# POOL makes the first pass's gate codes, with a reordered up stage and product maximum

**Profile.** One profiled execution on the slowest core, in us unless ns is written; L12 is line 12 of the kernel. 1 busy time (PEld: TensorE's weight loads), 2 busy tenths in 40 slices (PEclk: granted clock), 3 DMA queues, 4 the chain that ended last, 5 costly groups with the idle time before them and its releaser, 6 DMA issues.

```text
span 1000.9 us, 13508 instructions
## 1 busy us (share of the span) xinstructions
PE 901.5 (90%) x4904; PEld 487.6 (49%) x4904; DVE 647.9 (65%) x739; ACT 451.1 (45%) x474; POOL 4.0 (0%) x17
## 2 busy tenths in 40 slices
PE   6999998999999999999999999970019999999998
PEld 5999993444444444444444444430004444444443
DVE  0355778746556555367787879679967788766511
ACT  1112341343334333488888884218865444444100
POOL 0000000000000000000000000000000000000000
PEclk9999999999999999999999999995559999999999
DMA  8998864323352222589999635999987799978221
GB/s 281 375 379 299 296 213 158 126 95 126 126 224 108 100 104 94 221 304 373 381 356 350 246 130 200 393 422 381 418 345 259 281 342 349 346 280 327 84 84 63
DMA packets 68054, 251.23 MB, mean 251 GB/s; under 512 B 6002, under 2 KB 6002, under 8 KB 68018
## 3 DMA queue, kind: packets, MB, share of 16 engines
q1 hardware_dynamic: 58642, 200.30, 55.0%
q10 hardware_dynamic: 9376, 50.48, 12.3%
HBM read 177.09 MB, written 73.66 MB: 251 GB/s over the span
## 4 chain that ended last, share of the span: by engine, by line
PE 76%; DMA 9%; DVE 7%; ACT 3%; issue 3%; DVEq 0%; POOL 0%; SPq 0%; ACTq 0%; POOLq 0%
PE bank L679 13%; PE bank L678 13%; PE bank L677 13%; PE bank L627 11%; PE bank L718 6%; PE bank L719 6%; PE bank L720 6%; DMA back_ring<-product_scratch 4%; DMA up_ring<-up_scratch 4%; DVE act_codes L1030 2%; PE wt_bank L638 1%; ACT umag L580 1%; PE bank L615 1%; DMA x_ring<-in_x_dram 1%; PE bias_bank L719 1%
## 5 line engine op out<-in xcount | busy, mean ns | idle before, releaser
L501 ACT ACTIVATE stage<-bank 128x512 f32<-128x512 f32 x192 | 110.0, 593 | 208.7 <-PE bank L679 157.4
L718 PE MATMUL bank<-wt_down,o_even 128*128 128x512 f16 x192 | 73.9, 385 | 76.9 <-DVE o_even L1100 76.9
L677 PE MATMUL bank<-xq_head,wt_gate 128*128 (+1 forms) x336 | 127.9, 381 | 4.3 <-DVE xq_head L878 4.3
L679 PE MATMUL bank<-xq_head,wt_gate 128*128 (+1 forms) x336 | 128.1, 381 | 0.0
L678 PE MATMUL bank<-xq_head,wt_gate 128*128 (+1 forms) x336 | 128.0, 381 | 0.0
L677 PE MATMUL bank<-xq_head,wt_up 128*128 x336 | 127.3, 379 | 0.0
L678 PE MATMUL bank<-xq_head,wt_up 128*128 x336 | 127.3, 379 | 0.0
L679 PE MATMUL bank<-xq_head,wt_up 128*128 x336 | 127.3, 379 | 0.0
L891 DVE TENSOR_REDUCE tile_max<-stage 128x1 f32<-128x1536 f32 (+1 forms) x62 | 108.4, 1748 | 25.4 <-ACT stage L501 25.4
L627 PE MATMUL bank<-xt,w_ring 128*128 128x128 f32 x1024 | 121.7, 278 | 2.2 <-ACT xt L454 2.2
L627 PEld LDWEIGHTS bank<-xt,w_ring 128*128 128x128 f32 x1024 | 118.9, 195 | 2.4 <-ACT xt L454 2.4
(11 more groups left out here) (152 smaller groups left out, 1311.6 us busy)
## 6 DMA issues: line engine op xcount, KB each, us to landing
w_ring<-in_L_cond_W_dram SPq DMA_DIRECT2D x32, 1024.0 KB, 7.4
gate_scratch<-stage ACTq DMA_DIRECT2D x32, 768.0 KB, 3.3
gate_ring<-gate_scratch SPq DMA_DIRECT2D x32, 768.0 KB, 6.9
up_scratch<-stage ACTq DMA_DIRECT2D x32, 768.0 KB, 7.1
up_again<-up_scratch SPq DMA_DIRECT2D x32, 768.0 KB, 5.5
gate_again<-gate_scratch SPq DMA_DIRECT2D x32, 768.0 KB, 7.2
up_ring<-up_scratch SPq DMA_DIRECT2D x30, 768.0 KB, 9.7
product_scratch<-prod_ring SPq DMA_DIRECT2D x19, 768.0 KB, 5.6
```

Source lines behind the costliest of these rows:

```text
L501: nc.scalar.activation(stage[:, q % 2, n % PIECE_TILES, :], psum[n % BANKS][:, :], ACT.Copy)\
L677: nc.tensor.matmul(bank[:, :], w_hi, x_hi, start=(k == 0), stop=False)
L679: mm = nc.tensor.matmul(bank[:, :], w_lo, x_hi, start=False, stop=(k == KH - 1))
L718: nc.tensor.matmul(bank, o_hi, wt_down[:, 0, k, :], start=(k == 0), stop=False)
```

**Starting point.**

| what | value |
|---|---|
| median of 3 runs | 1001.27 us (1000.76 to 1002.22) |
| the profiled execution: its own time, its span | 1002.87 us, 1000.9 us |
| mean granted clock of TensorE | 0.959 of full speed |
| busy: PE, DVE, ACT, POOL | 901.5, 647.9, 451.1, 4.0 us |
| ACT gate codes, 32 of 128x1536 | 50.2 us, 1572 ns each |
| DVE product maximum, 32 of 128x1536 | 54.5 us, 1753 ns each |

**Task.**

```python
def act_qdq(x):                       # 16 bits, one scale for the tensor
    scale = max(max(abs(x)) / 32767, 1e-12)
    return clip(round(x / scale), -32768, 32767) * scale

c    = einsum('bsd,bdh->bsh', x, W[cat]) + b[cat][:, None, :]
xq   = act_qdq(c)
up   = act_qdq(xq @ dequant(w_up).T)            # (32, 128, 1536)
gate = act_qdq(xq @ dequant(w_gate).T)
sig  = clip(round(sigmoid(gate) * 65536), 0, 65535) / 65536
gate = act_qdq(gate * sig)
o    = act_qdq(gate * up)
out  = x + o @ dequant(w_down).T                # 4-bit weights, blocks of 32
```

**Patch.** In the up stage, POOL makes the gate codes (`gate_code`), in a loop of its own that runs up to two pieces ahead. ACT makes the magnitude of every third piece, DVE that of the others, one piece ahead of its use. DVE's first-pass steps are placed tile by tile and not piece by piece, each behind the piece maximum, and `PASS2` is spread otherwise. In the product maximum, pieces 0 and 1 come last and stay in `up_ring`, from which the first two up codes are made with no reload; the first two gate pieces are loaded into ring slots that come free before that. The first piece of the down stage is coded and multiplied in thirds, and `k_y` is made after it.

```diff
@@ -32,8 +32,9 @@
 SPILLED = 19
 KEPT = PIECES - SPILLED
 AHEAD = 6
-PASS2 = {5: (0, 0, 2, 5), 6: (5, 4, 4, 4), 7: (4, 3, 1, 0)}
+PASS2 = {5: (0, 0, 3, 4), 6: (4, 4, 4, 4), 7: (4, 4, 1, 0)}
 MSLOTS = 4
+ACT_MAG = 3
 ACT_QMAX = 32767.0
...
@@ -106,10 +107,10 @@
         o_even = place("o_even", 96 * K, [Q, 2, PIECE_TILES, CHUNK], f16)
         o_odd_head = place("o_odd_head", R + 44 * K, [Q // 2, 2, PIECE_TILES, CHUNK], f16)
         o_odd_tail = place("o_odd_tail", 0, [Q // 2, 2, PIECE_TILES, CHUNK], f16)
-        up_again = place("up_again", R, [2, PIECE], f32)
-        gate_again = place("gate_again", R + 12 * K, [2, PIECE], f32)
-        ocode = place("ocode", R + 24 * K, [2, PIECE], i16)
-        sgn = place("sgn", R + 30 * K, [2, PIECE], i16)
+        gate_odd = place("gate_odd", R, [PIECE], f32)
+        ocode = place("ocode", R + 6 * K, [2, PIECE], i16)
+        sgn = place("sgn", R + 12 * K, [2, PIECE], i16)
+        gate_even = place("gate_even", R + 30 * K, [PIECE], f32)
         x_res = place("x_res", R + 36 * K, [2, H], f32)
         y_out = place("y_out", R + 40 * K, [2, H], f32)
...
+        def max_piece(k):
+
+            return (k - 2) % PIECES if k < 2 else k if k < PIECES - 2 else k - PIECES + 2
+
+        def up_again(q):
+
+            return up_ring[:, up_slot(PIECES - 4 + q % 2), :]
+
+        def gate_again(q):
+
+            return (gate_odd if q % 2 else gate_even)[:, :]
...
+        def mag_by_act(j):
+
+            return j % ACT_MAG == 0
+
+        def mags_to(j):
+
+            return sum(mag_by_act(i) == mag_by_act(j) for i in range(j + 1))
...
@@ -362,29 +385,32 @@
                 sp.dma_start(back_ring[:, back_slot(k), :], piece_rows(prod_dram, k)).then_inc(back_in[back_slot(k)], 16)
-            for n in range(PIECES - 2):
-                if n < AHEAD:
-                    sp.wait_ge(act_made, PIECES - AHEAD + n + 1)
+            for p in range(PIECES - 2):
+                n = max_piece(p + 2)
+                if p < AHEAD:
+                    sp.wait_ge(act_made, PIECES - AHEAD + p + 1)
                 else:
-                    sp.wait_ge(umag_made, 2 + n - AHEAD + 1)
+                    sp.wait_ge(umag_made, 2 + p - AHEAD + 1)
                 sp.wait_ge(stage_out[n % Q % 2], stored(n, 1))
-                sp.dma_start(up_ring[:, up_slot(n), :], piece_rows(up_dram, n)).then_inc(up_in[up_slot(n)], 16)
-
+                sp.dma_start(up_ring[:, up_slot(p), :], piece_rows(up_dram, n)).then_inc(up_in[up_slot(p)], 16)
+
+
+            def load_gate_again(n, q):
+                sp.dma_start(gate_again(q), piece_rows(gate_dram, n)).then_inc(gate_again_in[q % 2], 16)
             def load_again(n, q):
-                sp.dma_start(up_again[:, q % 2, :], piece_rows(up_dram, n)).then_inc(up_again_in[q % 2], 16)
-                sp.dma_start(gate_again[:, q % 2, :], piece_rows(gate_dram, n)).then_inc(gate_again_in[q % 2], 16)
+                sp.dma_start(up_again(q), piece_rows(up_dram, n)).then_inc(up_again_in[q % 2], 16)
+                load_gate_again(n, q)
             def load_x(b, r):
                 sp.dma_start(x_res[:, r % 2, :], x_flat[bass.ds(b, 1), :, :].rearrange("a s d -> (a s) d"))\
                     .then_inc(xres_in[r % 2], 16)
             for n in range(2):
+                sp.wait_ge(umag_made, PIECES - AHEAD + n + 1)
+                load_gate_again(n, n)
+            for n in range(2):
                 sp.wait_ge(stage_out[n], 16 * PIECES)
-            sp.wait_ge(umag_made, PIECES - 1)
-            load_again(0, 0)
-            sp.wait_ge(umag_made, PIECES)
-            load_again(1, 1)
             for q in range(2):
                 load_x(q, q)
...
@@ -436,7 +462,20 @@
                 pool.wait_ge(part_max, which + 1)
                 nc.gpsimd.partition_all_reduce(am[which], pm[which], P, RMAX).then_inc(all_max, 1)
-            for which in range(PROD + 1):
+            def gate_code(j):
+                pool.wait_ge(scale_ready, R_GATE)
+                pool.wait_ge(gate_in[j % RING], 16 * (j // RING) + 16)
+                if j >= 2:
+                    pool.wait_ge(sig_made, j - 1)
+                    pool.wait_ge(mag_scalar if mag_by_act(j - 2) else mag_vector, mags_to(j - 2))
+                nc.gpsimd.tensor_scalar(code[:, j % 2, :], gate_ring[:, j % RING, :], k_g, 0.0,
+                                        ALU.mult, ALU.add).then_inc(code_made, 1)
+
+            for which in range(GATE + 1):
+                over_partitions(which)
+            for j in range(PIECES):
+                gate_code(j)
+            for which in range(ACTV, PROD + 1):
                 over_partitions(which)
...
@@ -531,14 +570,6 @@
                 gate_chunk(i, False, 2, False)
-            def gate_code(j):
-                act.wait_ge(scale_ready, R_GATE)
-                act.wait_ge(gate_in[j % RING], 16 * (j // RING) + 16)
-                if j >= 2:
-                    act.wait_ge(mag_vector if j % 2 else mag_scalar, j // 2)
-                nc.scalar.activation(code[:, j % 2, :], gate_ring[:, j % RING, :], ACT.Copy, scale=k_g)\
-                    .then_inc(code_made, 1)
...
@@ -557,12 +588,8 @@
                 for n in range(NT):
                     copy_tile(CHUNKS + c, n, False, up_dram, 1)
                     if j < PIECES and due(PASS1[c], n, NT):
-                        if j == 0:
-                            gate_code(0)
-                        if j + 1 < PIECES:
-                            gate_code(j + 1)
                         sigmoid(j)
-                        if j % 2 == 0:
+                        if mag_by_act(j):
                             code_magnitude(j)
                         j += 1
...
@@ -589,11 +616,12 @@
                     act.wait_ge(gate_again_in[q % 2], 32 * i + (16 if q < 2 else 32))
                     if not first or q >= 2:
                         act.wait_ge(signed_made, Q * i + q - 1)
-                    nc.scalar.activation(sgn[:, q % 2, :], gate_again[:, q % 2, :], ACT.Sign).then_inc(sgn_made, 1)
-                    act.wait_ge(up_again_in[q % 2], 32 * i + (16 if q < 2 else 32))
+                    nc.scalar.activation(sgn[:, q % 2, :], gate_again(q), ACT.Sign).then_inc(sgn_made, 1)
+                    if not first or q >= 2:
+                        act.wait_ge(up_again_in[q % 2], 32 * i + (0 if q < 2 else 16))
                     if not first or q >= 2:
                         act.wait_ge(o_ready, Q * i + q - 1)
-                    nc.scalar.activation(ocode[:, q % 2, :], up_again[:, q % 2, :], ACT.Copy, scale=k_u)\
+                    nc.scalar.activation(ocode[:, q % 2, :], up_again(q), ACT.Copy, scale=k_u)\
                         .then_inc(ucode_made, 1)
...
@@ -706,18 +734,30 @@
                 tile_matmul(2 * CHUNKS - 1, CHUNKS - 1, n, wt_up, False)
+            def down_tile(h, q, r, t):
+                k, bank = PIECE_TILES * q + t, down_bank(h, r)
+                o_hi, o_lo = (o_slot(h, q)[:, part, t, r * P:(r + 1) * P] for part in range(2))
+                nc.tensor.matmul(bank, o_hi, wt_down[:, 0, k, :], start=(k == 0), stop=False)
+                nc.tensor.matmul(bank, o_hi, wt_down[:, 1, k, :], start=False, stop=False)
+                return nc.tensor.matmul(bank, o_lo, wt_down[:, 0, k, :], start=False, stop=(k == NT - 1))
+
+            def first_piece():
+                for t in range(PIECE_TILES):
+                    if t < PIECE_TILES - 1:
+                        pe.wait_ge(third_ready, t + 1)
+                    else:
+                        pe.wait_ge(o_ready, 1)
+                    for r in range(BPC):
+                        mm = down_tile(0, 0, r, t)
+                mm.then_inc(piece_used, 1)
+
             def down_quarter(i, h, q, first):
                 pe.wait_ge(o_ready, Q * i + q + 1)
                 for r in range(BPC):
                     if q == 0 and not first:
                         pe.wait_ge(y_made, BPC * (i - 2) + r + 1)
-                    bank = down_bank(h, r)
                     for t in range(PIECE_TILES):
-                        k = PIECE_TILES * q + t
-                        o_hi, o_lo = (o_slot(h, q)[:, part, t, r * P:(r + 1) * P] for part in range(2))
-                        nc.tensor.matmul(bank, o_hi, wt_down[:, 0, k, :], start=(k == 0), stop=False)
-                        nc.tensor.matmul(bank, o_hi, wt_down[:, 1, k, :], start=False, stop=False)
-                        mm = nc.tensor.matmul(bank, o_lo, wt_down[:, 0, k, :], start=False, stop=(k == NT - 1))
+                        mm = down_tile(h, q, r, t)
                     if q == Q - 1:
                         mm.then_inc(out_done, 1)
...
@@ -991,7 +1034,7 @@
                 if j >= 2:
                     dve.wait_ge(product_made, j - 1)
                 V.tensor_scalar(cmag[:, j % 2, :], code[:, j % 2, :], -1.0, None, ALU.mult).then_inc(neg_made, 1)
-                dve.wait_ge(neg_made, j // 2 + 1)
+                dve.wait_ge(neg_made, mags_to(j))
```

(74 more changed lines are left out.)

**Estimate beforehand.** TensorE was taken to bound the up and down stages, so only its standstill between them could shrink: 4 us at the up stage's end plus 6.5 us before the down stage, 10.5 us off 1001.3, so 991 us, range 985 to 1005.

**Outcome.** The kernel now needs 0.91% less time.

The changed kernel takes 992.49 us (median of 4 runs, 991.51 to 993.21); the ratio to the kernel before is 0.9909, with a 95% interval of 0.9892 to 0.9926; the kernel before, run again beside it, had a median of 1001.59 us. The change is clear of the noise and smaller than 2%. The profiled execution has a span of 991.4 us, 9.5 less than before.

The account below looks back on a forecast made before the run.

Parts of the forecast that it names:

- the first part: End of the up stage: the last tile maxima, 4.6 us after the last up matmul, come earlier; counted as 4 us.
- the second: Change from up to down stage: shorter wait for gates, first piece in thirds and `k_y` later; counted as 6.5 us.
- That only this standstill could shrink: TensorE stands still from about 669.2 to 746.02 us; work moved inside the up stage costs nothing while DVE keeps up.
- The tail of the up stage: After the last up matmul: gate codes off ACT and magnitudes a step ahead end first pass and reloads earlier; 4 us.
- The turn to the down stage: Up to the first down matmul: earlier `sgn`, thirds and `k_y`, with DVE's chain a little less tight; 6.5 us.
- the wait for the gate load: After the last `umag`: up pieces still in the ring and gates loaded earlier let `sgn` start near 733; 4.3 us.
- the opening piece in thirds: Before the first down matmul: thirds put 1.4 us in place of the 3.55 between 742.47 and 746.02; 2.1 us.
- `k_y` moved behind the first codes: Before the first down matmul: making `k_y` later gives 0.2 us.
- The product maximum kept its pace: Between up and down stage: the product maximum, DVE and the `up_ring` loads in step, keeps its length.
- The strongest way to slower: Up stage: each POOL code costs DVE 1.57 us, six chunks grow 4 us each, giving 1015 us; about one in seven.

**Why the prediction was right, and where it was not.**

The forecast was 991 us, with 10.5 us taken off; 992.49 us was measured, a ratio of 0.9909 (0.9892 to 0.9926), so about 9.1 us (7.4 to 10.8). The cause is that from TensorE's last up matmul to its first down matmul, where it stands still, the kernel takes 66.3 us in place of 77.2. These 11.0 us come in two independent parts. In the profiled executions the conditional layer, which is unchanged, happened to take 1.1 us longer, and the down stage 0.3, which brings the difference of the spans to 9.5. That the sum of 10.5 us came so near is partly luck: it had the first part 1 us too small and the second 0.5 us too large.

**That only this standstill could shrink: right.** From the start of the gate matmuls to the last up matmul both kernels take 514.5 us. DVE's and ACT's work there was rearranged, and TensorE was busy 31.00 of 31 us before and after.

**The tail of the up stage, forecast 4 us: right in kind, 1 us too small, and it needs only one of the two causes named.** Last up matmul to first up magnitude went from 8.61 to 3.65 us. The mechanism holds: the second pass (the product's 16-bit codes) waits for products read back from DRAM, those wait for the end of the first pass (the products and their maximum), and the last tile maximum stood behind the last of these codes. The first pass's last product now begins 69.0 us before the last up matmul in place of 59.8, and the last code 6.0 us before it in place of 2.3 us behind it. But the prediction put this down to "the gate codes off ACT" together with the magnitudes made a step ahead. With POOL's codes taken back to ACT and all else as changed, the kernel took 992.51 us and the tail 3.63 us: POOL's codes bring nothing here. With the turn as changed and, in the up stage, only DVE's steps (placed tile by tile, the magnitude one piece ahead), the tail was also 3.63 us and the time 994.36 us (ratio 0.9936, 0.9915 to 0.9957); with only the new spread of the second pass it stayed at 8.8 us. With POOL's codes as the only change to the kernel before, the tail was 4.36 us and the time 995.61 us (ratio 0.9931, 0.9914 to 0.9947). So the order and POOL's codes are two ways to nearly the same gain: before, ACT's codes waited 19.4 us for DVE's magnitudes and DVE 35.9 us for ACT's sigmoids, and either change cuts the second wait to some 10 us. The last product of the first pass comes 7.7 us earlier with the order and 5.6 with POOL's codes, and the tail follows. With the order TensorE's own end bounds the tail (the last tile maximum waits 1.37 us for ACT's copy of the last matmul's result), so that POOL's codes add nothing. Placement and magnitude ahead were not run apart.

**The turn to the down stage, forecast 6.5 us: 6.0.** First up magnitude to first down matmul went from 68.62 to 62.61 us; with this half of the change alone on the kernel before it was 62.45 us, and the kernel took 997.36 us (ratio 0.9950, 0.9933 to 0.9967). Its terms: the wait for the gate load (5.67 us of load, of which ACT stood idle for 4.36), forecast 4.3 us, gave 3.7 (`sgn`, the signs of the first gate piece, began 59.91 us behind the first up magnitude before, 56.19 after). The 0.6 us short are 0.36 in which `sgn` still waits for its load and 0.3 by which the row of up magnitudes was longer. Keeping two up pieces and loading the gates early were not run apart, so the shares of the two in the 3.7 us are open. The rest: the opening piece in thirds, forecast 2.1 us, brought the first down matmul nearer by 1.9 us; `k_y` moved behind the first codes, forecast 0.2, gave 0.4 (DVE's step from the scale to the first code took 0.68 us with `k_y` in it and 0.25 without). With the opening piece whole, the kernel took 992.01 us: in the time the thirds can't be measured. In the profiles they can, up to the last matmul: from the first code to it are 252.6 to 253.0 us in five kernels with thirds, and 254.0 to 254.7 in three without. Behind it come another 3.8 to 4.9 us, in which the difference is lost. The product maximum kept its pace, as forecast, one piece in 1.88 us.

**The strongest way to slower, POOL and DVE in each other's way: it is real, and paid from DVE's idle time.** Lines of DVE and POOL from the timeline of the changed kernel near 446 us (`sigq` is the rounded sigmoid, `prod_ring` the product, `tile_max` the maximum of a stage buffer):

```profile
444.00 1.75 DVE L1056 CUSTOM_DVE_ANT_0 prod_ring<-cmag,sigq 128x1536 f32<-128x1536 int16 x1
...
444.28 2.89 POOL L471 TENSOR_SCALAR code<-gate_ring,scal 128x1536 int16<-128x1536 f32 x1 [2.46 <-DVE cmag L1038]
...
445.68 1.75 DVE L934 TENSOR_REDUCE tile_max<-stage 128x1 f32<-128x1536 f32 x1
...
447.34 0.95 DVE L1045 TENSOR_SCALAR sigq<-sig 128x1536 uint16<-128x1536 f32 x1
447.53 2.17 POOL L471 TENSOR_SCALAR code<-gate_ring,scal 128x1536 int16<-128x1536 f32 x1 [0.36 <-ACT cmag L584]
...
448.44 2.87 DVE L1056 CUSTOM_DVE_ANT_0 prod_ring<-cmag,sigq 128x1536 f32<-128x1536 int16 x1
```

Where POOL meets no such DVE instruction its code takes 1.55 us. Started 0.28 us behind DVE's product it takes 2.89, and ends 1.4 us behind the product's end, as if it had waited for it. Its next one, started in a `sigq`, takes 2.17, and the product behind it takes 2.87 in place of 1.75. The maximum of one tensor at 445.68 keeps its 1.75 us with POOL at work. The Trainium skill's page "SBUF — State Buffer", section "Who interferes with whom", says that VectorE with two inputs in SBUF, or in a two-port mode, and a reading GpSimd exclude each other for a whole instruction, the later one waiting, and that reductions do not contend. The trace agrees, with these numbers. The prediction's price was 1.57 us of DVE per code. Over the whole kernel DVE was busy 666.2 us with POOL's codes and 654.5 with the same codes back on ACT: 11.7 us for 32 codes, 0.37 each, a quarter of that price. Between 454 and 547 us DVE was busy 91.27 of 93 us with POOL's codes and 80.59 without (91 instructions against 86), and TensorE was full in both. How much dearer the codes could have been before TensorE waits, no run shows.

**What to carry to other kernels.**

Two engines that wait for each other in turn (code, magnitude, sigmoid, product) can be freed by the order of the steps (here with one item made a step ahead) as well as by moving work to a third engine; try the order first, and then measure whether the third engine still brings anything. Where a bound engine (here TensorE) has a standstill between stages, cut the profile at its last and next instruction: while that engine stays full elsewhere, a change to other engines is worth what it takes from that stretch and no more. Two up pieces kept on chip and two gate pieces loaded early into slots that come free at the stage's end cut ACT's wait for the load from 4.36 to 0.36 us, and the row of up magnitudes grew by no more than 0.3 us.

**What the runs showed of the hardware.**

POOL makes a 128x1536 int16 code from float32 in 1.55 us when undisturbed, no slower than ACT's 1.57, but 2.57 us in the mean of the changed kernel, where it overlaps with DVE's products and rounded sigmoids. The lines of the changed kernel's up stage (busy, mean ns, idle before and releasers):

```profile
L471 POOL TENSOR_SCALAR code<-gate_ring,scal 128x1536 int16<-128x1536 f32 x32 | 82.1, 2565 | 85.1 <-DVE cmag L1038 52.5 <-ACT cmag L584 16.8 <-ACT sig L577 8.0
...
L1056 DVE CUSTOM_DVE_ANT_0 prod_ring<-cmag,sigq 128x1536 f32<-128x1536 int16 x23 | 43.7, 1899 | 0.9
L1045 DVE TENSOR_SCALAR sigq<-sig 128x1536 uint16<-128x1536 f32 x32 | 38.5, 1205 | 11.2 <-ACT sig L577 10.2
```

DVE paid too: its `sigq` went from 956 to 1205 ns in the mean (955 with the codes back on ACT), its product into `prod_ring` from 1758 to 1899 ns (1753). A busy share counts this waiting as work, so DVE's 30.35 of 31 us is not 30.35 us of arithmetic.

After the standstill, in which TensorE was idle for 65.7 to 76.9 us, its first down matmuls ran at a granted clock of 0.50, which is 1.2 GHz, and the later ones at 1.00. This took 5.5 us in the kernel before and 2.5 in the changed one. It did not follow the length of the standstill: 65.7 us idle gave 5.8 us with only the order of the steps and the turn changed, and 65.9 gave 2.5.
